# A macaron block (experts, delta-rule attention, experts): inversion and scan in one block, two kinds of block without GpSimd's drain, and TensorE products on ones or the identity at stage openings

### What does this kernel compute?

```python
x = x + 0.5 * moe(layernorm(x))     # softmax router, top 2 of 8, silu-gated experts
x = x + attn(layernorm(x))
x = x + 0.5 * moe(layernorm(x))

def attn(x):                        # shapes (b, n, 8 heads, 32)
    q, k, v = silu(x @ Wq), l2norm(silu(x @ Wk)), silu(x @ Wv)
    log_f = log_sigmoid(x @ Wf1 @ Wf2)
    beta = 2 * sigmoid(x @ Wbeta)
    # each token is two steps of one scan over S (32 x 32 per head):
    #   S = exp(g) S + a (b^T S) + k v^T,   with a = -beta k exp(log_f), then a = -beta k
    #   o = q^T S, taken at the second step
    y = o * sigmoid(x @ Wog1 @ Wog2)
    y = y / sqrt(mean(y*y per head) + eps) * norm_w
    return y @ Wo
```

### What does the change do?

- The scan has no block of its own. Its engine programs are appended to those of the inversion's block, and its tiles are carved out of `a_sb`, `ng`, `pr` and `zz` instead of being allocated. The attention's `xa`, `xr` and `o` lie in `a_sb` and `tm`.
- GpSimd stages unit 0 once the values are there, and unit 1 once the inversion's first set of terms is formed. Three 512-column products on the identity ahead of the scan go away.
- The blocks of `clear` and of `experts` end without GpSimd's drain.
- TensorE multiplies ones seven times (512 columns each) where the attention opens, the identity four times where a stage between scans opens, and the identity twice where the second experts open. The results land in a bank that nobody reads.

```diff
@@ -66,7 +66,7 @@
     starts = [n for i, n in enumerate(nums) if i == 0 or nums[i - 1] != n - 1]
     ends = [n for i, n in enumerate(nums) if i == len(nums) - 1 or nums[i + 1] != n + 1]
     runs = [range(a, b + 1) for a, b in zip(starts, ends)]
-    with nc.Block() as block:
+    with nc.Block(no_gpsimd_drain=True) as block:
 
         @block.sync
         def _(sp):
@@ -675,6 +675,8 @@
 
         def first_tensor(pe):
             pe.wait_ge(s_cst, 16 * 2)
+            for n in range(2):
+                pe.matmul(psum[7][:, :], ident[:, :], ident[:, 0:1].to_broadcast([P, 512]), start=True, stop=True)
 
         def first_gpsimd(pool):
             pool.wait_ge(s_cst, 16 * 2)
@@ -1175,7 +1178,7 @@
             dve.memset(eps4[:, :], 4 * EPS)
             dve.memset(mask[:, :], 1.0).then_inc(s_init, 1)
             dve.wait_ge(s_init, 1)
-            dve.memset(mask[:, :].rearrange("p (u s) -> p u s", s=GS)[:, :, 0:1], 0.0)
+            dve.memset(mask[:, :].rearrange("p (u s) -> p u s", s=GS)[:, :, 0:1], 0.0).then_inc(s_init, 1)
             dve.memset(S[:, :, :], 0.0)
             xa, stats = first_rows["xa"], first_rows["stats"]
             for h in range(2):
@@ -1196,7 +1199,7 @@
                 dve.tensor_scalar(wo[:, c, :], wo[:, c, :], nw[:, c:c + 1], None, ALU.mult)
             Routing.start(dve, table, lasting)
 
-        setup = Setup(setup_sync, setup_scalar, setup_vector, setup_vector_end, s_const, s_w, loads)
+        setup = Setup(setup_sync, setup_scalar, setup_vector, setup_vector_end, s_const, s_init, s_w, loads)
         env = locals()
 
         def emission(tag):
@@ -1221,21 +1224,25 @@
             b.update({n: sem(n) for n in ("pre", "nxt")})
             return b
 
-        def rows(sb, z, b, begins):
-
-            b["o"], b["xr"] = sb("o", [P, CHAINS, PT], at=z), sb("xr", [P, BATCH * PT // P, DIM], at=z)
+        def rows(sb, b, a_sb, tm, begins):
+
+            NT = BATCH * PT // P
+            flat = a_sb[:, :, :].rearrange("p g c -> p (g c)")
+            b["o"] = tm[:, 0:CHAINS * PT].rearrange("p (c t) -> p c t", c=CHAINS)
+            b["xa"], b["xr"] = (flat[:, i * NT * DIM:(i + 1) * NT * DIM].rearrange("p (i d) -> p i d", i=NT) for i in range(2))
             if begins:
-                b["xa"], b["ya"] = (sb(n, [P, BATCH * PT // P, DIM], at=z) for n in ("xa", "ya"))
-                b["stats"] = sb("stats", [P, BATCH * PT // P, 6], at=z)
+                b["stats"] = sb("stats", [P, NT, 6])
 
         def one(tag, s, nxt):
             scope, sb, sem, sems = emission(tag)
             with scope:
                 b = fetched(sem)
-                decays_and_triangles(nc, sb, sem, psum, s, env, nxt is None)
+                a_sb, tm = sb("a_sb", [P, CHAINS * UN, PAIR * RW]), sb("tm", [P, HQ * HS])
+                rows(sb, b, a_sb, tm, nxt is not None)
+                decays_and_triangles(nc, sb, sem, psum, s, nxt, env, b, a_sb, tm)
                 with ExitStack() as z:
-                    rows(sb, z, b, nxt is not None)
-                    scan(nc, sb, sem, psum, s, env, b, nxt)
+                    if nxt is not None:
+                        b["ya"] = sb("ya", [P, BATCH * PT // P, DIM], at=z)
                     between(nc, sb, sem, psum, s, nxt, env, b, routing)
                 clear(nc, sems)
 
@@ -1333,8 +1340,17 @@
                                       start=(kc == 0), stop=(kc == KCH - 1))
                     i.then_inc(s_mm, 1)
 
+                def spin(a, b):
+                    pe.matmul(psum[7][:, :], a, b.to_broadcast([P, 512]), start=True, stop=True)
+
                 if setup is not None:
+                    pe.wait_ge(setup.s_init, 2)
+                    for n in range(7):
+                        spin(env["mask"][:, 1:1 + P], env["mask"][:, 1:2])
                     pe.wait_ge(setup.s_const, 16)
+                else:
+                    for n in range(4):
+                        spin(ident[:, :], ident[:, 0:1])
                 for first in (0, 2):
                     for j in range(first, first + 2) if ends else ():
                         pe.wait_ge(s_sqy, j + 1)
...
@@ -1865,16 +1880,18 @@
     return t[bass.ds(first + b * SEQ + n * PT, PT), :].rearrange("(i p) d -> p i d", p=P)
 
 
-def invert(nc, scope, sb, sem, psum, s, env, a_sb, a_top, tk, s_tk):
+def invert_and_scan(nc, scope, sb, sem, psum, s, nxt, env, z, a_sb, a_top, tk, s_tk, tm):
 
     ident, ta, mask, xT, fg, wv, wrank, v, gt = (env[n] for n in "ident ta mask xT fg wv wrank v gt".split())
 
     def tb(name, shape):
         return sb(name, shape, at=scope)
 
-    ng, tm = tb("ng", [P, HQ * HS]), tb("tm", [P, HQ * HS])
+    ng = tb("ng", [P, HQ * HS])
     aq = tb("aq", [P, CT, HQ, SUB])
     zz, pr = tb("zz", [P, HQ * CT * CT]), tb("pr", [P, 3, HQ * CT * CT])
+    pr_all = pr[:, :, :].rearrange("p n x -> p (n x)")
+    steps = scan(sem, psum, s, env, z, nxt, a_sb[:, :, :].rearrange("p g c -> p (g c)")[:, SUB * HQ * SUB:], ng, pr_all, zz)
 
     s_zero, s_one, s_tp, s_ev, s_fine = sem("zero"), sem("one"), sem("tp"), sem("gev"), sem("fine")
     s_diag, s_aq, s_tc, s_bk, s_bke = sem("diag"), sem("aq"), sem("tc"), sem("bk"), sem("bke")
@@ -2047,7 +2064,17 @@
         def _(pool):
             pool.wait_ge(s_ev, GROUPS)
             scatter(pool, env["kept_rows"], env["kept_slots"], env["xs"], env["pool_sems"]["scat"])
+            pool.wait_ge(s_vale, 4)
+            steps.open_gpsimd(pool, 0)
+            pool.wait_ge(s_inv, SMALL + FORMED[0][-1])
+            steps.open_gpsimd(pool, 1)
             pool.wait_ge(env["pool_sems"]["scat"], (s + 1) * (16 * TOPK * GT))
+            steps.gpsimd(pool)
+
+        @block.sync
+        def _(sp):
+            sp.wait_ge(s_bk, 12)
+            steps.sync(sp)
 
         @block.tensor
         def _(pe):
@@ -2129,6 +2156,7 @@
             pe.wait_ge(s_tc, 4)
             back(10)
             back(11)
+            steps.tensor(pe)
 
         @block.scalar
         def _(act):
@@ -2206,6 +2234,8 @@
             compact(slice(CT + CT // 2, SUB), slice(0, CT), x_sum[1])
             for n in range(8, 12):
                 back(n)
+            act.wait_ge(s_bke, 12)
+            steps.scalar(act)
 
         @block.vector
         def _(dve):
@@ -2219,9 +2249,22 @@
             dve.wait_ge(s_one, 1)
             dve.wait_ge(s_diag, 1)
             inverse(dve)
-
-
-def scan(nc, sb, sem, psum, s, env, z, nxt):
+            dve.wait_ge(s_acc, PARTS + len(TERMS[1]))
+            steps.vector(dve)
+
+
+@dataclass
+class Scan:
+
+    sync: object
+    open_gpsimd: object
+    gpsimd: object
+    tensor: object
+    scalar: object
+    vector: object
+
+
+def scan(sem, psum, s, env, z, nxt, home0, home1, home2, home3):
 
 
     k, q, kb, v, eg, ek, ta, S, ident = (env[n] for n in "k q kb v eg ek ta S ident".split())
@@ scan @@
-        kq = [tb(f"kq{i}", [P, CHAINS, KQ]) for i in range(2)]
...
-        with nc.Block() as block:
-
-            @block.sync
...
-            @block.gpsimd
-            def _(pool):
-                for i in range(2):
-                    pool.memset(vi[i][:, :, :, 0:1], 0.0).then_inc(s_pad, 1)
...
-                for b in range(2):
-                    stage(b, b, True)
...
-                for n in range(3):
-                    spin(512)
-                with pe.Fori(0, UN // 2) as j:
...
+    def carve(home, shapes):
+        out, at = [], 0
+        for c, x in shapes:
+            out.append(home[:, at:at + c * x].rearrange("p (c x) -> p c x", c=c))
+            at += c * x
+        return out
+
+    ROWS = [(CHAINS, KQ), (CHAINS, SUB), (CHAINS, CT * 2)]
+    HALF = (HC, SUB)
+    kq, kd, vi = ([None, None] for _ in range(3))
+    kq[0], kd[0], vi[0] = carve(home0, ROWS)
+    kq[1], kd[1], vi[1], *halves = carve(home1, ROWS + [HALF] * 8)
+    Rt, R, D, U = halves[0:2], halves[2:4], halves[4:6], halves[6:8]
+    tu0, tu1, ar0, ar1 = carve(home2, [(CHAINS, SUB)] * 2 + [(CHAINS, KQ)] * 2)
+    tu, ar = [tu0, tu1], [ar0, ar1]
+    dS = carve(home3, [HALF] * 2)
+    vi = [t.rearrange("p c (t r) -> p c t r", r=2) for t in vi]
+    b_p = [psum[f][:, 0:HC * RO].rearrange("p (c x) -> p c x", c=HC) for f in range(2)]
+    b_u = [psum[2 + f][:, 0:HC * HD] for f in range(2)]
...
+    def sync(sp):
+        if nxt is not None:
+            for b in range(BATCH):
+                sp.dma_start(xa[:, 2 * b:2 * b + 2, :], pass_rows(env["x1"], nxt, b)).then_inc(s_nxt, 16)
+        for b in range(BATCH):
+            sp.wait_ge(s_S[1], 2 * b + 5)
+            sp.dma_start(z["xr"][:, 2 * b:2 * b + 2, :], pass_rows(env["x1"], s, b)).then_inc(s_pre, 16)
+        sp.wait_ge(s_pre, 16 * BATCH)
+
+    def stage(pool, u, b, first):
+        def t(x, at=0, step=CT):
+            return x[:, :, bass.ds(u * step + at, CT)]
+        if not first:
+            pool.wait_ge(s_r[1], u - 1)
+            pool.wait_ge(s_kr, u - 1)
+            pool.wait_ge(s_Rt[1], u - 1)
+        keys = kq[b][:, :, 0:SUB].rearrange("p c (t r) -> p c t r", r=2)
```

(164 more changed lines are left out.)

159 lines of the change are left out of this document (removed).

### What does the profiler show before the change?

The page is one execution under the profiler, slowest core; times in us unless marked ns, Lnnn a source line. Parts: engine busy times, 40 slices in busy tenths (PEclk is TensorE's granted clock), DMA queues, the critical chain, the costliest instruction groups (busy, mean ns, idle before and its releaser), DMA issues. The chain is left out here.

```text
span 1899.1 us, 69284 instructions
## 1 busy us (share of the span) xinstructions
PE 1604.6 (84%) x26548; PEld 1309.6 (69%) x26549; DVE 1120.4 (59%) x3424; ACT 775.0 (41%) x1805; POOL 752.1 (40%) x944
## 2 busy tenths in 40 slices
PE   5499999999477888778888788877976999999995
PEld 5499999999235565355654556545564999999994
DVE  7646444444267777777777777777765446444442
ACT  2143333333267334574345643457433443333331
POOL 2454422222054651455523655236552124422221
PEclk9999999999689998799886999879888999999997
DMA  9563423323200200001000010000101743333234
GB/s 301 180 181 79 84 45 50 48 47 47 64 3 7 69 22 23 3 8 68 23 23 2 8 68 23 23 2 8 46 23 60 221 121 71 76 67 48 46 50 111
DMA packets 84233, 116.23 MB, mean 61 GB/s; under 512 B 12952, under 2 KB 74464, under 8 KB 82016
## 3 DMA queue, kind: packets, MB, share of 16 engines
q1 hardware_dynamic: 56224, 76.27, 13.1%
q0 software_dynamic: 27360, 37.80, 11.4%
q10 hardware_dynamic: 544, 0.86, 0.1%
HBM read 64.87 MB, written 54.21 MB: 63 GB/s over the span
## 5 line engine op out<-in xcount | busy, mean ns | idle before, releaser
L1059 POOL DMA_INDIRECT x<-ffn_yout,ffn_place x142 | 223.2, 1572 | 531.2 <-DVE ffn_yout L991 454.9
L997 DVE TENSOR_TENSOR ffn_inner<-ffn_inner,ffn_bank 128x512 f32<-128x512 f32 x142 | 97.7, 688 | 343.3 <-PE ffn_bank L871 340.9
L871 PE MATMUL ffn_bank<-ffn_tileT,ffn_gate_now 128*128 128x128 f32 x2272 | 280.2, 277 | 0.0
L871 PE MATMUL ffn_bank<-ffn_tileT,ffn_up_now 128*128 128x128 f32 x2272 | 278.0, 276 | 0.0
L952 ACT ACTIVATE ffn_inner<-ffn_bank 128x512 f32<-128x512 f32 x142 | 84.8, 597 | 459.2 <-PE ffn_bank L871 459.2
L881 PE MATMUL ffn_bank<-ffn_w,ffn_inner 128*128 x1136 | 269.0, 380 | 1.7 <-DVE ffn_yout L991 1.7
L871 PEld LDWEIGHTS ffn_bank<-ffn_tileT,ffn_gate_now 128*128 128x128 f32 x2272 | 268.4, 194 | 0.1
L871 PEld LDWEIGHTS ffn_bank<-ffn_tileT,ffn_up_now 128*128 128x128 f32 x2272 | 266.4, 193 | 0.0
L881 PEld LDWEIGHTS ffn_bank<-ffn_w,ffn_inner 128*128 128x128 f32 x1136 | 205.0, 190 | 24.5 <-issue 2.5
L814 ACT COPY ffn_gate_now<-ffn_w 128x1024 f32 x142 | 148.4, 1045 | 29.3 <-issue 22.2
L814 DVE COPY ffn_up_now<-ffn_w 128x1024 f32 x142 | 98.9, 696 | 52.5 <-issue 42.0
(11 more groups left out here) (552 smaller groups left out, 3201.2 us busy)
## 6 DMA issues: line engine op xcount, KB each, us to landing
ffn_w<-in_w1t_dram SPq DMA_DIRECT2D x16, 1024.0 KB, 5.4
ffn_tile<-xs SPq DMA_DIRECT2D x122, 130.0 KB, 2.1
ffn_w<-in_w2t_dram SPq DMA_DIRECT2D x16, 512.0 KB, 6.7
ffn_x<-in_x_dram SPq DMA_DIRECT2D x16, 256.0 KB, 5.7
x<-ffn_x SPq DMA_DIRECT2D x16, 256.0 KB, 6.5
pass_xa<-x SPq DMA_DIRECT2D x12, 256.0 KB, 3.4
pass_xr<-x SPq DMA_DIRECT2D x12, 256.0 KB, 2.7
x<-pass_xr SPq DMA_DIRECT2D x12, 256.0 KB, 2.1
```

Of the source, the lines that this page charges most:

```text
L871: t = pe.matmul(bank[:, i * P:(i + 1) * P], half_now[half][b][:, k, i * P:(i + 1) * P], rowsT[b][:, k * P:(k + 1) * P], start=(k == 0), st ...
L997: dve.tensor_tensor(inner[b][:, :], inner[b][:, :], p_u[b][:, :], ALU.mult).then_inc(s_act, 1)
L1059: pool.indirect_dma_start(total, bass.IndirectOffsetOnAxis(ap=place[b][:, 0:1], axis=0), yout[b][:, :], None, compute_op=ALU.add).then_inc ...
```

### How fast was the old version?

| what | value |
|---|---|
| median of three runs | 1904.99 us |
| the profiled execution's own time | 1900.9 us |
| its span | 1899.1 us |
| mean granted TensorE clock | 0.927 |
| TensorE busy (PE) | 1604.6 us (84%) |
| VectorE busy (DVE) | 1120.4 us (59%) |
| ScalarE busy (ACT) | 775.0 us (41%) |
| GpSimd busy (POOL) | 752.1 us (40%) |

### What did the forecast say?

No single engine was taken to bound the attention passes, but chains across engines cut by block ends. Terms 11.5 + 5 + 1 + 2 - 0.5 + 1 = 20 us, less 1 for contention, gave 1886 us, range 1877 to 1896.

### Faster or slower?

The kernel needs nearly the same time, 0.42% less.

The changed kernel takes 1897.48 us (median of seven runs, 1896.24 to 1899.52) against 1906.23 us for the kernel before (median of seven, 1902.61 to 1911.25). The ratio is 0.9958, with a 95% interval of 0.9948 to 0.9969: 8.7 us faster, where 19 us were forecast.

The account below looks back on a forecast made before the run.

Parts of the forecast that it names:

- hand-over to the scan, four times: From inversion to scan: GpSimd staging under the inversion in one block saves 2.9 us, times four, 11.5 us.
- GpSimd's drain behind the first experts: Between the first experts and the attention: some 6.5 us look like GpSimd's drain behind indirect DMAs; 5 us counted, once.
- warm TensorE as the attention opens: First attention stage: 16 transposes take 4.72 us at the 1.2 GHz level; warmed up, 2 us less expected.
- warm TensorE between scans, three times: Stages between scans: the four products bring about 1 us in all, VectorE being busy 3.9 of every 4 us.
- products ahead of the second experts: Opening of the second experts: two 512-column products at 1.2 GHz take 3.4 us and delay real work; 0.5 us lost.
- GpSimd's staging beside VectorE: Under the inversions: GpSimd's work beside VectorE may give back a few tenths each time; 1 us taken off for contention.
- scans: The four scans themselves: the prediction's sum has no term for a change in their length.
- clearing blocks without the drain: Ends of the clear blocks: leaving out GpSimd's drain gives perhaps 0.2 us each, 1 us together.
- the two structural terms: Inversion and scan in one block, 11.5 us, and no GpSimd drain behind the first experts, 5 us.
- The risk named: Merged block's end: the drain moves behind the scatters, 6.5 us four times, giving about 1911 us; slower had chance 0.03.

### Why was the prediction right in its direction and wrong in its size?

The forecast was 1886 us, 19 us less than the 1905 us known then; 8.7 us came. The hand-overs and the drain brought 17.4 us, where 16.5 us were forecast for them. The gain fell short because two costs had been put at 1 us together: GpSimd's staging slowed VectorE and made the four inversions 5.7 us longer, and the four scans became 6.0 us longer, which the instructions of the products at the openings account for. Term by term, each from the traces:

| term | forecast, us | measured, us |
|---|---|---|
| hand-over to the scan, four times | 11.5 | 4 x (3.06 - 0.29) = 11.1 |
| GpSimd's drain behind the first experts | 5 | 6.3 |
| warm TensorE as the attention opens | 2 | 1.3 |
| warm TensorE between scans, three times | 1 | 2.1 |
| products ahead of the second experts | -0.5 | -1.2 |
| GpSimd's staging beside VectorE | -1 | -(0.88 + 1.33 + 2.13 + 1.31) = -5.7 |
| scans | 0 | 4 x -1.5 = -6.0 |
| clearing blocks without the drain | 1 | -0.2 |
| sum | 19 | 7.7 |

The drain's term is the time from TensorE's last product in the experts to VectorE's first instruction in the attention: 497.00 - 483.15 = 13.85 us before, 491.38 - 483.79 = 7.59 us after. The staging's term sets each inversion of the changed kernel against one of the kernel before in which the clock was at 1.2 GHz for about as long (52.79 us with 10.2 us of it, 51.37 us with 3.4 us or less). The clearing blocks' term is the change of VectorE's gap at four stage ends (0.66, 0.94, 0.89 and 0.94 us before, 0.76, 0.99, 0.94 and 0.99 us after): leaving out the drain there gained nothing. The terms of the attention's opening, between scans and of the second experts are means of the five traces that have full-width products there (the changed kernel twice and three variants of it) against the three without: 48.2 against 49.5 us to the first pass, 62.7 against 63.4 us between scans, 20.15 against 18.95 us from ScalarE's table load to the first product with `w2`. The opening's is the least certain: its five and three values spread over 47.0 to 48.8 and 48.7 to 50.5 us, and in the profiled executions of the kernels before and after it took 48.67 us both times. The scan's is 71.5 us, the mean of 16 scans of four traces with these products at the openings and none ahead of the scan, against 69.95 us before, where the four scans take 67.91 to 71.13 us.

**Right: the two structural terms.** The forecast was that with the scan in the inversion's block GpSimd stages under the inversion and each hand-over loses 2.9 us, and that some 5 us of the wait behind the first experts are GpSimd's drain. Putting the scan into the inversion's block took 2.8 us out of each hand-over. Leaving out the drain took 6.3 us out of the end of the first experts; with the drains put back the kernel took 1902.2 us instead of 1897.5. The gain of 1 us forecast for the clearing blocks did not come. With the merged block and the drains left out, no products at the openings, and GpSimd kept off VectorE's last terms, the kernel took 1889.7 us beside 1903.0 us for the kernel before, 13.4 us less.

**Wrong, first step: the work moved under the inversion was taken as nearly free.** The prediction allowed a few tenths of a microsecond each time for GpSimd beside VectorE. In two of the four inversions GpSimd's multiplications for the scan's second unit fell on one 128x384 addition on VectorE, whose inputs both lie in SBUF, and it took 1.85 us instead of 0.55. VectorE was the engine on the path, and these inversions became 1.3 us longer. In the two others, where the clock was at 1.2 GHz for 10.2 us, the staging fell on a 128x640 addition, which took 1.66 and 2.96 us instead of 0.82, and they became 0.9 and 2.1 us longer than an inversion of the kernel before with as long a stretch at that clock. In a second trace of the changed kernel all four inversions were of this second kind. When the staging of unit 1 was held back until VectorE was done, the 128x384 addition took 0.57 us, the inversions of the first kind were 1.1 us shorter, and the hand-over stayed at 0.30 us: nothing needed unit 1 that early. The kernel then took 1893.3 us instead of 1897.5 and 1895.9 in its two runs; the intervals overlap, so this rests on the stage times. The multiplication just ahead of the 128x384 addition, which has one operand in PSUM, took 0.48 us with GpSimd busy and 0.47 us without. By the Trainium skill, "GPSIMD Engine Reference", section 1, Specifications, the two engines share their SBUF interfaces and collide when a VectorE instruction has two SBUF inputs; this trace agrees in both cases.

**Wrong, second step: the products on ones or the identity were priced by clock and by their own time alone, and a longer scan was put at nothing.** Where they stand they came out near the forecast of 2, 1 and -0.5 us. They gained 1.3 us at the attention's opening and 2.1 us between scans, and lost 1.2 us ahead of the second experts. But the scans behind them became 1.5 us longer than before and 2 us longer than the same scans without them. They took 71.5 us with the products at the openings, 69.5 us with those left out (8 scans of two kernels), and 72.3 us with the products kept as instructions of 8 columns. So it is the presence of the instructions and not their work.

Nearly all of it stands in the first and the third scan, 73.1 us on the mean with the products and 69.8 us without; the second and the fourth took 69.8 and 69.3 us. Much of the time is lost as TensorE's waits in the first units of a scan, 1.0 to 1.9 us long in the changed kernel's first, in the middle of products that are ready. Those of over 0.6 us come to 12.2 us over the changed kernel's four scans, to 7.9 us in the kernel before and to 8.0 us with the products left out.

With the products left out altogether the kernel took 1894.5 us instead of 1897.5. With these products left out and unit 1 staged late it took 1889.7 us, beside 1895.9 us for the changed kernel in the same rounds, and no run of the one reached any run of the other.

That TensorE's waits in the scan are waits for code is the likeliest reading and not shown directly: the profile names no releaser for them. But each of the 59 such waits in the nine traces ends 2.2 to 3.0 us after a 16 KB instruction transfer has started. By the Trainium skill, "Runtime: NRT & Kernel Launch", section Instruction fetch mechanics, an engine streams its code in blocks of 16 KiB and the cost of crossing one is mostly hidden. The block size agrees with the 0.05 MB in 3 transfers at the start of a scan; the waits are up to 3.2 us long, so here the measured cost is not hidden if the reading is right. Which of the extra instructions moves which wait was not tried.

The forecast also held the gain between scans down to 1 us because VectorE is busy for 3.9 of every 4 us there. In the kernel before that is so for 8 us (728 to 736); in the 4 us behind them VectorE is busy for 0.95 us.

**The risk named did not come.** It was that the drain would move to the end of the merged block and cost 6.5 us four times. GpSimd's last work in the merged block ends 7.9 us ahead of the last update of `S`, and in the first three passes VectorE goes on 0.5 us behind that update; both are as in the kernel before, so the drain stays covered.

### What carries over to other kernels?

Merge two blocks when one waits at the boundary only for the other's last engine, and then stage the second's data only as early as it is needed: work on GpSimd beside VectorE instructions with two SBUF inputs slows the engine that sets the end. Price a warming product by three things, its own time, the clock it buys, and the instructions it puts ahead of a loop; try it once with its columns cut to 8, which separates the last from the first two. When GpSimd has just issued indirect DMAs, look at the gap behind its block, since a drain that nothing needs can cost 6 us.

### What did the runs show of the hardware that was not expected?

- Behind indirect DMAs of GpSimd a block's end cost 6 us more with GpSimd's drain than without: VectorE's gap was 13.27 and 13.69 us with it and 7.02 us without. Where GpSimd had been idle two such ends in a row cost 0.94 us with the drain and 0.99 us without.
- GpSimd's multiplications lengthened VectorE additions with both inputs in SBUF by a factor of 3.4 to 3.6 (128x384 from 0.55 to 1.85 us, 128x640 from 0.82 to 2.96 us), and left alone a multiplication with an operand in PSUM (0.47 and 0.48 us).
- The products at the openings, the nearest of them over 100 us ahead of a scan, made a scan about 2 us longer on the mean of four, most of it in its first units, with 8 columns as with 512. In the first scan of the kernel with 8 columns the granted clock was 0.63 over the first 16.6 us, and 0.90 in the kernel without the products. The clock stood at 1.2 GHz for 17.1 us of the one scan, with 5.1 us of waits of over 0.6 us, and for 3.4 us of the other, with 1.8 us. The two do not always go together: the third scan without the products had 17.1 us at 1.2 GHz with 1.7 us of such waits.
